# VectorE's order in an attention step: the mask ahead of the reciprocal, behind a memset

### What is the reference?

```python
scores = jnp.einsum('bqhd,bkhd->bhqk', q, k_all) * SCALE
scores = jnp.where(valid[:, None, None, :], scores, -1e+30)
probs = jax.nn.softmax(scores, axis=-1)
o = jnp.einsum('bhqk,bkhd->bqhd', probs, v_all)
o = o.reshape(bsz, seqlen, HQ * D)
return jnp.einsum('bse,de->bsd', o, Wo)
```

### What was edited?

VectorE's list of stages is put in another order: the mask of unit n now stands ahead of the reciprocal of unit n-1. A memset of a new 128x1 tile, which nothing reads, is issued behind the wait for the scores and ahead of the mask.

```diff
+        tick = sb("tick", [P, 1])
...
                 if unit % HK == 0:
                     wait(dve, k_loaded[par], loads_into(tile, unit) * 16 * K_LOADS)
                 dve.wait_ge(scores_done, n + 1)
+                nc.vector.memset(tick[:, :], 0.0)
...
-            pipeline(dve, TILES, UNITS, [(await_scores, HK), (invert, HK + 1), (mask_and_max, HK), (normalise, HK + 1), (low_keys, HK - 2), (scale_weights, 0), (low_weights, 0)], peeled=2)
+            pipeline(dve, TILES, UNITS, [(await_scores, HK), (mask_and_max, HK), (invert, HK + 1), (normalise, HK + 1), (low_keys, HK - 2), (scale_weights, 0), (low_weights, 0)], peeled=2)
```

### What did one profiled run look like?

How to read it: one execution, slowest core, us unless ns; L and a number is a source line. 1 busy time by engine, 2 the same in 40 slices (tenths; PEclk the granted TensorE clock), 3 DMA queues, 4 the chain that set the end, 5 groups by cost and what they waited for, 6 DMA issues and landing times. The chain is left out here.

```text
span 2104.0 us, 50124 instructions
## 1 busy us (share of the span) xinstructions
PE 2031.8 (97%) x14864; PEld 1813.3 (86%) x14864; DVE 1507.5 (72%) x4195; ACT 1524.7 (72%) x3858; POOL 817.9 (39%) x1084
## 2 busy tenths in 40 slices
PE   7999999999989999999999999999999999998897
PEld 5888888888868899999999999999999999986775
DVE  2578777777757777777776777776776776765876
ACT  4378888888877787787787787787787787773443
POOL 0066776766753333343333333343333333320000
PEclk9999999999999999999999999999999999999998
DMA  6744443333468878888888888888888888840111
GB/s 177 191 139 123 126 114 102 104 106 104 110 182 292 304 251 268 285 259 264 284 266 257 279 268 258 285 270 253 283 269 262 270 277 261 262 141 26 51 51 36
DMA packets 344660, 426.62 MB, mean 203 GB/s; under 512 B 32049, under 2 KB 279729, under 8 KB 344562
## 3 DMA queue, kind: packets, MB, share of 16 engines
q1 hardware_dynamic: 307312, 293.08, 46.5%
q0 software_dynamic: 36288, 132.14, 18.3%
q10 hardware_dynamic: 962, 0.25, 0.1%
HBM read 370.68 MB, written 54.67 MB: 202 GB/s over the span
## 5 line engine op out<-in xcount | busy, mean ns | idle before, releaser
L1064 PE MATMUL outs<-probs_t,v_seq 128*128 128x128 f32 x4096 | 548.8, 277 | 0.4 <-ACT heads L1003 0.4
L1064 PEld LDWEIGHTS outs<-probs_t,v_seq 128*128 128x128 f32 x4096 | 497.3, 192 | 10.9 <-ACT heads L1003 5.9
L863 POOL TENSOR_TENSOR q_lo<-q_seq,q_hi 128x128 fp32r<-128x128 f32 x256 | 167.9, 656 | 687.8 <-ACT q_hi L956 686.5
L963 ACT ACTIVATE probs_t<-cached_t 128x512 f32<-128x512 f32 x512 | 302.0, 590 | 159.6 <-PE cached_t L1045 159.2
L944 ACT ACTIVATE probs<-scored,top 128x544 f32<-128x544 f32 x512 | 382.4, 747 | 8.2 <-DVE top L888 7.9
L888 DVE CUSTOM_DVE_ANT_0 scored<-scores,mask_rows 128x544 f32<-128x544 f32 x512 | 361.3, 706 | 0.0
L1045 PE MATMUL cached_t<-ident,probs 128*128 128x128 f32 x2048 | 308.3, 273 | 1.1 <-ACT probs_t L963 1.1
L855 POOL DMA_INDIRECT v_seq<-in_v_cache,rows_now x252 | 258.0, 1024 | 81.7 <-issue 81.7
L1035 PE MATMUL scores<-k_seq,q_seq 128*128 128x288 f32 (+1 forms) x1024 | 282.8, 399 | 4.9 <-PEq L105 4.0
L894 DVE RECIPROCAL inverse<-total 128x1 f32<-128x1 f32 x512 | 83.7, 163 | 275.8 <-PE scores L1031 202.7
L1045 PEld LDWEIGHTS cached_t<-ident,probs 128*128 128x128 f32 x2048 | 246.0, 141 | 30.0 <-issue 4.2
(11 more groups left out here) (173 smaller groups left out, 3503.4 us busy)
## 6 DMA issues: line engine op xcount, KB each, us to landing
k_seq<-in_k_turned SPq DMA_DIRECT2D x1024, 128.0 KB, 2.6
q_kept<-staged SPq DMA_DIRECT2D x128, 256.0 KB, 2.3
q_seq<-q_kept SPq DMA_DIRECT2D x64, 512.0 KB, 5.7
mask_rows<-mask_rows_kept SPq DMA_DIRECT2D x64, 272.0 KB, 4.3
v_seq<-in_w_turned SPq DMA_DIRECT2D x48, 256.0 KB, 3.6
v_kept<-staged SPq DMA_DIRECT2D x128, 64.0 KB, 2.4
v_seq<-in_wo_turned SPq DMA_DIRECT2D x16, 512.0 KB, 4.0
k_kept<-staged SPq DMA_DIRECT2D x32, 256.0 KB, 2.3
```

The lines of the kernel that those rows point to most:

```text
L963: nc.scalar.activation(probs_t[:, unit % 2, 0:CH, :], cached_t[:, :, :], ACT.Copy).then_inc(cached_kept, 1)
L1064: ins = nc.tensor.matmul(outs[:, i, quad * P:(quad + 1) * P], v_seq[par][:, c, h * D:(h + 1) * D], probs_t[:, unit % 2, c, :], start=(c == ...
```

### How long did it take before?

| what | before |
| --- | --- |
| device time, median of 3 runs | 2109.02 us (2107.1 to 2112.51) |
| the profiled execution | 2105.82 us, span 2104.0 us |
| PE busy | 2031.8 us (97%) |
| PEld busy | 1813.3 us (86%) |
| VectorE (DVE) busy | 1507.5 us (72%) |
| ScalarE (ACT) busy | 1524.7 us (72%) |
| GpSimd (POOL) busy | 817.9 us (39%) |

### Faster or slower?

Run time stayed within half a per cent, up by 0.28%.

The changed kernel took 2116.38 us (median of 15 runs, 2112.64 to 2120.8) against 2110.22 us (15 runs, 2107.1 to 2112.92): a ratio of 1.0028, 95% interval 1.002 to 1.0036. It is slower by about 6 us. The execution that was profiled took 2120.76 us, the second slowest of the 15, so its span of 2118.9 us shows more than the median's loss, and the profiled execution of the kernel before (2105.82 us) was faster than all of its 15. What follows compares stretches of the two profiles, not their spans.

The account below looks back on a forecast made before the run. The prediction took TensorE to bound the attention, with VectorE's added 0.2 us a unit covered by its waits for scores. The terms summed to about 0, plus 1 us for tighter pairs: 2110 us, from 2103 to 2122.

Parts of the forecast that it names:

- the 1 us that was added for tight pairs: Attention: an allowance of 1 us for pairs of units with less room than the one examined, on a sum of about 0.
- An earlier mask has little to give: Attention, 700 to 1700 us: TensorE waited for a mask only 4 times, so at most 2.2 us could come back.
- The memset takes the reciprocal's place in front of the mask, for 0.08 us: VectorE ahead of the mask: memset estimated at the reciprocal's 0.08 us, so after an idle wait the mask starts as before.
- The open reciprocal costs VectorE 0.2 us a step: VectorE behind the mask: reciprocal and handover lie open, 0.2 us a unit, 80 us over 408 units, covered by 216 us of waits.
- The even mask, moved by 0.2 us, still ends in time: Even unit, mask behind k_lo: it ends 0.37 us before the next scores; moved 0.2 us, some 0.1 us stays for the signal.
- The sum is about 0: Whole attention: VectorE's added work fits in its waits and delayed probabilities cost nothing, so the net change is about 0.
- The way to be slower that was named: Even masks: handover 0.3 us instead of 0.2, 256 pairs lose about 0.06 us each, 2125 us; slower by over 0.3%: chance 0.24.

### Why was the prediction right, and what it missed?

The forecast was 2110 us, between 2103 and 2122, most likely within 0.3%. The kernel measured 2116.38 us, 0.28% slower than before (interval 0.2 to 0.36%): within the range, and a small loss rather than none. That it stayed within 0.3% is luck: the loss has a cause that the forecast's sum left out, and it is six times the 1 us that was added for tight pairs.

**The main cause.** The reciprocal, behind the mask, pushes the normalisation of the probabilities back by 0.21 us. Once a sequence GpSimd issues four gathers of values in a row, and q_lo, the low part of the queries for the next odd unit, stands behind them in its queue. At unit 15 of each tile (of its 32 units, counted from 0) the normalisation now falls later into the third gather and takes 0.70 instead of 0.48 us, so k_lo, the low part of the keys, starts 0.43 us later behind the mask. It still runs when the fourth gather begins, and that gather takes 1.38 instead of 0.94 us; q_lo ends too late, and TensorE, the bound of the attention, waits: 0.33 us at every unit 15, 4.6 us net in tiles 2 to 15, of the 6.2 us between the medians. With the gathers issued in two parts around q_lo, the changed kernel took 2106.56 us, and the old order with the same gathers 2108.93 us. With the change kept but no normalisation waiting for a reciprocal of its own step, it took 2109.16 us, against 2110.86 us for the kernel before, timed beside these three.

**An earlier mask has little to give: held.** The forecast took TensorE to set the pace, busy for 991.75 of 1000 us with 2.2 us of waits for masks. All of those waits lay ahead of 755 us, where weights of the second layer are still staged; behind that, no wait for a mask was left to win back. With the gathers in two parts, which removes the loss, the changed order measured 2106.56 us and the old one 2108.93 us, and the two intervals overlap.

**The memset takes the reciprocal's place in front of the mask, for 0.08 us: right in the outcome, wrong in the step.** It takes 59 ns, but beside the mask: a mask started 0.12 us behind the last product of its scores before and starts 0.05 us behind it after. With the memset alone the kernel took 2109.73 us, a ratio of 0.9998.

**The open reciprocal costs VectorE 0.2 us a step: held.** The normalisation starts 0.84 instead of 0.63 us behind the mask's start. That it can also be made longer by GpSimd, as at unit 15, wasn't in the forecast.

**The even mask, moved by 0.2 us, still ends in time: right in the outcome, wrong in the step.** It didn't move: 2.25 us behind the odd mask in both kernels. Before, the normalisation started just ahead of q_lo and k_lo was held up to 0.98 us; after, q_lo starts first, the normalisation takes 0.69 instead of 0.48 us, and k_lo runs in 0.71 us.

**"The sum is about 0": the step that failed.** The forecast followed VectorE's delay only to what waits on VectorE, the masks and the transposes. It left out the work that shares something with VectorE without waiting on it: GpSimd's gathers, and behind them q_lo, which at unit 15 ended 0.15 us ahead of the scores, where odd units with no gathers ahead of them had 1.4 us and more. The way to be slower that was named (a handover of 0.3 us, every even mask late, 2125 us) did not come to pass: the handover was 0.2 us and no ordinary pair lost time. The loss came almost all in one step of 32.

**What stays open.** The profiled execution of the changed kernel also lost 6.2 us in the first two tiles, where the second layer's weights are staged and VectorE waits for their DMAs. Against the same trace of the kernel before, the changed order with its gathers in two parts lost 5.7 us there, and the three other kernels 1.5 to 2.6 us. So the changed order may cost something in these tiles; but the 5.7 us were in the kernel that measured the fastest median, 2106.56 us, and with one profile each it isn't settled. The 1.6 us between 4.6 and 6.2 us aren't placed.

### What carries over to other kernels?

When an operation is moved on an engine with idle time, look not only at who waits for it but at what runs beside it on the engine it can block: here VectorE's free 0.2 us became a late gather on GpSimd. Look for the one step of a period in which the bounding engine's input comes with no room, since an average step with 1.4 us to spare says nothing of it. Work that is issued in a burst, like four gathers, is better split around the short operation that stands behind it in the queue.

### What did the runs show of the hardware?

In these traces VectorE and GpSimd delay each other, and the one that starts first keeps its short time. A normalisation (128x512) that started 0.06 us behind q_lo took 0.69 instead of 0.48 us; a q_lo that started 0.08 us behind the normalisation took 0.72 instead of 0.47 us. A gather that began 0.14 us into a k_lo took 1.38 us; the 30 gathers of the kernel before within which a k_lo began took 0.94 us. Not every such overlap costs time: a normalisation that began 0.22 us into a gather took 0.48 us, one that began 0.49 us into it 0.70 us, and a k_lo that began 0.62 us into a gather took 0.72 us, as long as one with no gather beside it.

The Trainium skill, page "SBUF — State Buffer", section "Who interferes with whom", states that a VectorE instruction with two SBUF inputs contends with a GpSimd instruction that reads SBUF, and that the order of issue decides which of them is blocked. The traces agree for k_lo, which has two inputs in SBUF, and the gathers that begin under it, whose row numbers lie in SBUF. The same section of the Trainium skill reports that a `tensor_tensor` was not seen to stall a DMA; k_lo is one, and here it made the issue of a gather take 1.38 instead of 0.94 us, so the measurement decides.
